# A long convolution contracted over 32 tokens in four row tiles, its filter held on the chip for all channels

**Profile.** The page is one execution under the profiler, slowest core; times in us unless marked ns, Lnnn a source line. Parts: engine busy times, 40 slices in busy tenths (PEclk is TensorE's granted clock), DMA queues, the critical chain, the costliest instruction groups (busy, mean ns, idle before and its releaser), DMA issues.

```text
span 1672.1 us, 31550 instructions
## 1 busy us (share of the span) xinstructions
PE 1520.6 (91%) x9964; PEld 1425.8 (85%) x9964; DVE 1174.8 (70%) x2406; ACT 1021.7 (61%) x2326; POOL 738.5 (44%) x891
## 2 busy tenths in 40 slices
PE   5199999999999999969999999999667777999998
PEld 4099999999999999968999999999666666888886
DVE  2368998989999999877777777777111115888887
ACT  0088887777777778766666666666000004777776
POOL 0012333232333332288666666664000005999996
PEclk9599999999999999979999999999899998999999
DMA  5854444444444444246655655654899997999996
GB/s 160 257 188 150 183 183 183 183 172 158 157 155 157 157 167 157 78 138 204 191 181 179 192 184 178 192 187 161 215 229 232 231 227 210 309 310 305 318 311 210
DMA packets 178491, 331.86 MB, mean 198 GB/s; under 512 B 12938, under 2 KB 83566, under 8 KB 176465
## 3 DMA queue, kind: packets, MB, share of 16 engines
q1 hardware_dynamic: 177617, 329.06, 62.2%
q10 hardware_dynamic: 768, 1.48, 0.4%
HBM read 223.17 MB, written 106.63 MB: 197 GB/s over the span
## 4 chain that ended last, share of the span: by engine, by line
PE 80%; DMA 12%; SPq 3%; DVE 2%; POOL 2%; issue 1%; ACT 1%; POOLq 0%; DVEq 0%; ACTq 0%
PE psum L1319 22%; PE psum L1295 17%; PE psum L1283 10%; PE psum L1298 10%; DMA src<-x_proj 9%; PE psum L1432 9%; PE psum L1448 4%; PE psum L1420 3%; PE psum L1336 2%; DMA band<-zeros 1%; PE psum L1384 1%; PE psum L1385 1%; POOL xn L685 1%; SPq L414 1%; SPq L383 1%
## 5 line engine op out<-in xcount | busy, mean ns | idle before, releaser
L1295 PE MATMUL psum<-wf_parts,xT_hi 128*128 128x388 f32 x1568 | 326.6, 350 | 0.8 <-ACT xT_hi L778 0.8
L685 POOL TENSOR_SCALAR xn<-hin 128x192 f32<-128x192 f32 x200 | 238.0, 1201 | 129.6 <-DMA hin<-h_tokens 129.3
L1295 PEld LDWEIGHTS psum<-wf_parts,xT_hi 128*128 128x128 f32 x1568 | 268.1, 190 | 1.2 <-ACT xT_hi L778 1.2
L1005 DVE TENSOR_TENSOR xT_lo<-psum,xT_hi 128x1024 fp32r<-128x1024 f32 x196 | 237.8, 1213 | 33.6 <-ACT xT_hi L778 33.5
L1283 PE MATMUL psum<-ident,patch 128*128 128x128 f32 x1568 | 205.6, 275 | 37.0 <-DVE patch L374 37.0
L778 ACT ACTIVATE xT_hi<-psum 128x1024 fp32r<-128x1024 f32 x196 | 200.9, 1025 | 57.5 <-PE psum L1283 57.5
L1283 PEld LDWEIGHTS psum<-ident,patch 128*128 128x128 f32 x1568 | 171.0, 141 | 39.6 <-issue 37.3
L1298 PE MATMUL psum<-wf_parts,xT_lo 128*128 128x194 f32 x1568 | 203.9, 272 | 0.0
L1298 PEld LDWEIGHTS psum<-wf_parts,xT_lo 128*128 128x128 f32 x1568 | 203.7, 192 | 0.0
L718 POOL TENSOR_TENSOR gy<-gy,Y 128x768 f32<-128x768 f32 x50 | 90.5, 1812 | 210.7 <-DVE coef L1168 210.2
L1432 PE MATMUL psum<-w_out_sb,sh 128*128 128x224 f32 (+1 forms) x800 | 167.9, 355 | 0.1
(11 more groups left out here) (163 smaller groups left out, 3404.5 us busy)
## 6 DMA issues: line engine op xcount, KB each, us to landing
band<-in_x SPq DMA_DIRECT2D x12, 6048.0 KB, 22.1
toep<-padded_filter SPq DMA_DIRECT2D x48, 540.8 KB
gates<-gate SPq DMA_DIRECT2D x50, 448.0 KB, 2.5
gy<-gates SPq DMA_DIRECT2D x50, 448.0 KB, 4.8
hin<-h_tokens SPq DMA_DIRECT2D x50, 390.0 KB, 3.9
hb<-h_tokens SPq DMA_DIRECT2D x50, 390.0 KB, 5.0
x_proj<-proj SPq DMA_DIRECT2D x100, 192.0 KB, 2.1
h_tokens<-htile SPq DMA_DIRECT2D x14, 1365.0 KB, 5.9
```

The costliest lines, as they stand in the source:

```text
L685: ins = nc.gpsimd.tensor_scalar(xn[s][:, q, 0:DIM], hin[s][:, q, 0:DIM], hin[s][:, q, DIM:DIM + 1], hin[s][:, q, DIM + 1:DIM + 2], ALU.sub ...
L1005: nc.vector.tensor_tensor(xT_lo[ww % 2][:, :, :].rearrange("p c b -> p (c b)"), ps[:, k:k + 2, :].rearrange("p k b -> p (k b)"), xT_hi[ww ...
L1295: nc.tensor.matmul(o, hi[:, c, :], wf_parts[:, c, :], start=(c == 0), stop=False)
```

**Timings so far.**

| | us |
|---|---|
| median of three runs | 1661.51 |
| the profiled execution: time / span | 1673.97 / 1672.1 |
| busy in the span: TensorE matmuls / weight loads | 1520.6 / 1425.8 |
| busy in the span: VectorE / ScalarE / GpSimd | 1174.8 / 1021.7 / 738.5 |

**Task.**

```python
x_proj, z_proj, v1, v2 = jnp.split(x @ w_in + b_in, 4, axis=-1)      # x: 128 x 197 x 192
filt = (sin(t * f / F) @ w_filt + b_filt).T                          # 192 x 197
conv = depthwise_conv1d(x_proj.transpose(0, 2, 1), filt[:, None, :], L // 2)[:, :, :L]
y = conv.transpose(0, 2, 1) * v1 * v2 * silu(z_proj)
return (y + x_short) @ w_out + b_out
```

**Change tried.** The projected tokens are stored by channel, as 32 rows by 7 steps by 128 images (token = 32 k + row), and a channel takes 32 partitions. A contraction over 197 tokens becomes seven products over 32 (the last over 5), each only for the output tokens that it can reach: 130, 162, 194, 197, 167, 135 and 103 columns. Four channels stand on the four quarters of the partitions, each writing a PSUM bank of its own, and the order of issue goes over the four channels inside each step. The shifted filter needs 32 rows and 228 columns for a channel, for all channels at once; it is loaded in 16 transfers among the batches of the projections. The tokens go through four buffers instead of two, a transfer for four channels, and the first four groups' transfers are issued ahead of the barrier. `Y` is laid out as two halves of 96 channels, copies wait for a whole group of eight channels, and the loops over groups are unrolled.

```diff
-TAP0 = 112
-TAP1 = NTOK - TAP0
-TAP1L = PTOK - TAP0
-HANK = TAP0 + NTOK
+ROWS = 32
+KTAPS = -(-NTOK // ROWS)
+TAP_N = [min(ROWS, NTOK - ROWS * k) for k in range(KTAPS)]
+TAP_T = [(max(0, SPAD - ROWS * k - (TAP_N[k] - 1)), min(NTOK, SPAD + NTOK - ROWS * k)) for k in range(KTAPS)]
+TAP_FIRST = next(k for k in range(KTAPS) if TAP_T[k] == (0, NTOK))
+TAP_ORDER = [TAP_FIRST] + [k for k in range(KTAPS) if k != TAP_FIRST]
+FILT0 = min(ROWS * k + TAP_T[k][0] for k in range(KTAPS))
+FILTN = max(ROWS * k + TAP_T[k][1] for k in range(KTAPS)) - FILT0
+NSLOT = 4
+YEARLY = 13
...
-    proj_scr = dram("x_proj", [PTOK, DIM, NIMG])
+    proj_scr = dram("x_proj", [DIM, ROWS, KTAPS, NIMG])
...
-    Y = r3.take("Y", [128, PTOK, DIM])
+    Y = r3.take("Y", [128, 2, PTOK, HALF])
...
+    early = Region(max(r2.at, big + 4 * PTOK * HALF))
+    toep_a = early.take("toep_a", [128, 2 * YEARLY, FILTN])
...
+    for s in range(NSLOT):
+        xin.append(r3.take(f"src{s}", [128, 2, KTAPS, 128]))
...
+    toep_b = r3.take("toep_b", [128, 2 * (NGROUP - YEARLY), FILTN])
...
+            def load_filter(n):
+                r, part = n % 4, n // 4
+                tile, g0 = ((toep_a, 0), (toep_b, YEARLY))[part // 2]
+                half = tile[:, :, :].shape[1] // 2
+                u0 = half * (part % 2)
+                shifted = bass.AP(tensor=filt_scr.tensor, offset=(HCG * (2 * g0 + u0) + r) * GPADW + FILT0,
+                                  ap=[[1, ROWS], [HCG * GPADW, half], [1, FILTN]])
+                sp.dma_start(tile[ROWS * r:ROWS * (r + 1), u0:u0 + half, :], shifted).then_inc(toep_loaded, 16)
...
-                        dst = proj_scr[bass.ds(QUAD * b, QUAD), hf * HALF:(hf + 1) * HALF, :]
-                        sp.dma_start(dst.rearrange("l d b -> d l b"), proj[p][:, hf, :, :]).then_inc(proj_stored[p], 16)
+                        p0, k = QUAD * b % ROWS, QUAD * b // ROWS
+                        sp.dma_start(proj_scr[hf * HALF:(hf + 1) * HALF, p0:p0 + QUAD, k, :], proj[p][:, hf, :, :]).then_inc(proj_stored[p], 16)
...
+            def load_tokens(g, u):
+
+                s, d0 = g % NSLOT, CG * g + HCG * u
+                sp.dma_start(xin[s][:, u, :, :].rearrange("p k b -> p (k b)"),
+                             proj_scr[d0:d0 + HCG, :, :, :].rearrange("d p k b -> (d p) (k b)")).then_inc(src_loaded[s][u], 16)
+
+            for i in range(NBATCH + 1):
+                step2(i, i % 2, i // 2, lambda d: 0 <= i - d < NBATCH)
+                n = i - LATE_STEPS - 3
+                if 0 <= n < 16:
+                    load_filter(n)
+            n = NBATCH // 2
             for s in range(2):
-                n = NBATCH // 2
+                sp.wait_ge(proj_stored[s], 32 * n)
+            for g in range(NSLOT):
+                for u in range(2):
+                    load_tokens(g, u)
...
-            for g in range(2):
-                for q in range(2):
-                    load_half(g, g, q)
-            with sp.Fori(0, NGROUP // 2 - 1) as j:
-                for s in range(2):
-                    for q in range(2):
-                        hold(sp, conv_in_psum, 4 * j + 2 * s + q + 1)
-                        load_half(2 * j + s + 2, s, q)
+            for g in range(NSLOT, NGROUP):
+                sp.wait_ge(conv_in_psum, g - NSLOT + 1)
+                for u in range(2):
+                    load_tokens(g, u)
...
-                    nc.tensor.matmul(o, src0[s][:, c, :], toep[s][:, c, 0:NTOK], start=True, stop=False)
-                    last = nc.tensor.matmul(o, src1[s][0:TAP1, c, :], toep[s][0:TAP1, c, TAP0:TAP0 + NTOK], start=False, stop=True)
...
+            def convolve(g):
+                s, slot = g % 2, g % NSLOT
+                tile, g0 = (toep_a, 0) if g < YEARLY else (toep_b, YEARLY)
+                wait(pe, conv_kept_act, g - 1)
+                wait(pe, conv_kept_dve, g - 1)
+                for u in range(2):
+                    pe.wait_ge(src_loaded[slot][u], 16 * (g // NSLOT + 1))
+                    for k in TAP_ORDER:
+                        t0, t1 = TAP_T[k]
+                        f0 = ROWS * k + t0 - FILT0
+                        for r in range(HCG):
+                            rows = slice(ROWS * r, ROWS * r + TAP_N[k])
+                            last = nc.tensor.matmul(ps[:, 4 * s + r, NTOK * u + t0:NTOK * u + t1], xin[slot][rows, u, k, :],
+                                                    tile[rows, 2 * (g - g0) + u, f0:f0 + t1 - t0],
+                                                    start=(k == TAP_ORDER[0]), stop=(k == TAP_ORDER[-1]))
+                last.then_inc(conv_in_psum, 1)
```

More of the change, by code:

```diff
@@ L207, in build @@
     r3 = Region(big)
-    Y = r3.take("Y", [128, PTOK, DIM])
+    Y = r3.take("Y", [128, 2, PTOK, HALF])
     after_y = r3.at
-    src0, src1, toep = [], [], []
-    for s in range(2):
[L212 to L216, removed]
+    early = Region(max(r2.at, big + 4 * PTOK * HALF))
+    toep_a = early.take("toep_a", [128, 2 * YEARLY, FILTN])
+    assert early.at <= after_y - 4 * (PTOK - NTOK) * HALF
+    xin = []
+    for s in range(NSLOT):
+        xin.append(r3.take(f"src{s}", [128, 2, KTAPS, 128]))
+        if s == 1:
+            slot1_end = r3.at
+    toep_b = r3.take("toep_b", [128, 2 * (NGROUP - YEARLY), FILTN])
     r4 = Region(after_y)
@@ L233, in build @@
     take_hb(0)
+    take_hb(1)
+    assert r4.at <= slot1_end
     take_gy(1)
-    take_hb(1)
-    assert r4.at <= slot0_end
     take_sh(1)
@@ L299, in build @@
     proj_stored = [S(f"proj_stored{s}") for s in range(2)]
-    taps_loaded = [[S(f"taps_loaded{s}{q}") for q in range(2)] for s in range(2)]
+    toep_loaded = S("toep_loaded")
+    src_loaded = [[S(f"src_loaded{s}{u}") for u in range(2)] for s in range(NSLOT)]
     conv_in_psum, conv_kept_act, conv_kept_dve, y_padded = (
@@ L447, in _ @@
                 .then_inc(pads_stored, 16)
+            for d0 in (0, HALF):
+                z = zeros[0:HALF, 0:128]
+                sp.dma_start(proj_scr[d0:d0 + HALF, PTOK - ROWS * (KTAPS - 1):ROWS, KTAPS - 1, :],
+                             bass.AP(tensor=z.tensor, offset=z.offset, ap=[z.ap[0], [0, ROWS * KTAPS - PTOK], [1, 128]]))\
+                    .then_inc(pads_stored, 16)
             sp.dma_start(short_scr[0:HALF, PTOK, :], zeros[0:HALF, 0:128]).then_inc(pads_stored, 16)
@@ L493, in _ @@
                 store_h(hh - 2, s)
-            sp.wait_ge(pads_stored, 48)
+            sp.wait_ge(pads_stored, 80)
             sp.wait_ge(cls_stored, 16)
@@ L518, in _ @@
             store_h(GRID - 2, 0)
+            def load_filter(n):
[6 more added lines that the diff above has]
+                sp.dma_start(tile[ROWS * r:ROWS * (r + 1), u0:u0 + half, :], shifted).then_inc(toep_loaded, 16)
             def step2(i, s, turn, on):
                 if on(-2):
-                    if not isinstance(i, int):
+                    if i == LATE_STEPS + 1:
                         for late in range(2):
@@ L539, in step2 @@
                     sp.dma_start(gate_scr[:, bass.ds(QUAD * b, QUAD), :], gate[p][:, :, :]).then_inc(gate_stored[p], 16)
-                if isinstance(i, int) and i == LATE_STEPS:
+                if i == LATE_STEPS:
                     store_h(GRID - 1, 1)
-            batches(sp, step2, 1)
-            for s in range(2):
-                n = NBATCH // 2
+            def load_tokens(g, u):
+                s, d0 = g % NSLOT, CG * g + HCG * u
+                sp.dma_start(xin[s][:, u, :, :].rearrange("p k b -> p (k b)"),
+                             proj_scr[d0:d0 + HCG, :, :, :].rearrange("d p k b -> (d p) (k b)")).then_inc(src_loaded[s][u], 16)
@@ L546, in _ @@
+            for i in range(NBATCH + 1):
[4 more added lines that the diff above has]
+            n = NBATCH // 2
+            for s in range(2):
+                sp.wait_ge(proj_stored[s], 32 * n)
+            for g in range(NSLOT):
+                for u in range(2):
+                    load_tokens(g, u)
+            for s in range(2):
                 sp.wait_ge(short_stored[s], 32 * n)
-                sp.wait_ge(proj_stored[s], 32 * n)
@@ L548, in _ @@
                 sp.wait_ge(gate_stored[s], 16 * n)
             leave(sp, 2)
[L552 to L558, removed]
@@ L593, in refill_gy @@
                 load_gy(i)
-            sp.wait_ge(conv_in_psum, 2 * (NGROUP - 1))
+            sp.wait_ge(conv_in_psum, NGROUP - 2)
             load_gy(0)
@@ L598, in _ @@
             load_sh(0)
-            load_gy(1)
             load_hb(1)
             leave(sp, 3)
+            load_gy(1)
             load_sh(1)
@@ L708, in _ @@
             leave(pool, 2)
-            nc.gpsimd.memset(Y[:, NTOK:PTOK, :], 0.0).then_inc(y_padded, 1)
+            nc.gpsimd.memset(Y[:, :, NTOK:PTOK, :], 0.0).then_inc(y_padded, 1)
             leave(pool, 3)
@@ L717, in gated @@
                 pool.wait_ge(gy_loaded[s], 16 * (i // GYS + 1))
-                nc.gpsimd.tensor_tensor(gy[s][:, :, 0:DIM], gy[s][:, :, 0:DIM], Y[:, QUAD * i:QUAD * i + QUAD, :], ALU.mult)\
```

(23 more changed lines are left out.)

**Predicted.** It took DMA to bound the convolution before and TensorE after. The stage going from 198 to 133 us saves 65, the early start some 8 more: 1661.5 - 73 = 1588 us, range 1550 to 1680.

**Outcome.** Faster: a run takes 5.5% less time than it did.

The changed kernel takes 1568.44 us (median of four runs, 1566.95 to 1570.5), the kernel before 1658.12 us beside it (median of four runs with the three of before, 1653.17 to 1668.87): ratio 0.9452, 95% interval 0.94 to 0.9503. The profiled execution after took 1569.01 us, its span is 1567.0 us.

The account below looks back on a forecast made before the run.

Parts of the forecast that it names:

- What bounds the stage: Convolution: DMA bounds it before (share 1.00, 198 us); after, tokens need 76 to 96 us and TensorE sets the end.
- How far the row tiles overlap: Convolution products: 399 us without overlap, 100 us with four row tiles fully side by side; three of four taken, 133 us.
- The strongest other side: Convolution: two records share a tile, only two overlap, 200 us (kernel 1655); no overlap 1855; slower by over 1% 0.20.
- The early start: Convolution's start: first loads leave ahead of the barrier, first product 15 us sooner, some 8 us counted in the sum.
- The base of the sum: Whole kernel: convolution stage of 198 us before the change, with the savings taken off 1661.5 us.

**Why the prediction was right.**

The prediction said 1588 us with a range of 1550 to 1680, faster. The kernel took 1568.44 us, 89.7 us less than before.

**Main cause.** The convolution was held by its transfers, more than half of them filter windows that were read again for every channel with 112 shifted copies. The change keeps a compact filter on the chip, and row tiles make TensorE short enough to use the room. Both are needed. With the windows' refills left out of the old kernel it took 1604.2 us, 56.0 us less than before: TensorE, with products over 112 and 85 tokens, was then busy 119.0 of 120 us. The row tiles bring the remaining 35.8 us. And with transfers of the old windows' size put back beside the row tiles (to DRAM, where nothing reads them) the kernel took 1660.3 us, as before, TensorE busy 29.9 of 40 us.

**What bounds the stage: right.** The prediction read a DMA share of 1.00 as the bound and TensorE as the next. After the change the share is 0.70 in the middle of the stage, TensorE is busy 39.0 of 40 us, and the products no longer wait for `src` (59.9 us before).

**How far the row tiles overlap: right in kind, too small in size.** The prediction took three tiles of four at work and 133 us for the stage. First product to last copy took 96.5 us. It priced a channel at 1.81 us for its columns and 0.27 us for 19 ns more on each record, divided by three. The trace has four records starting together and the next four after two cycles a column: 3.80 us for eight channels, where the columns alone on four tiles are 8 x 4,352 / 4 / 2.4 GHz = 3.63 us. The 19 ns a record all but vanished (a pack of four records costs some 3 ns more than its columns) and the divisor was 3.8. This term alone was 37 us too large.

**The strongest other side: did not happen as told.** The prediction feared that the two records of one product, on one tile, would hold the queue so that only two tiles overlap (1655 us). The start stamps show four at a time. The fear has a true core: with the order of issue turned to one channel after the other, 1.2 tiles were at work instead of 3.8 and the kernel took 2050.1 us. It is the order over the four channels inside each step that gives the overlap.

**The early start: wrong.** The step was "the first product, which came 23 us after the gate piece, can come 15 us sooner", 8 us in the sum. It took the end of the chain's first long wait for tokens (1185.41 + 13.48 us) for the stage's first product; the timeline has that at 1185.91, 9.95 us behind the gate. After the change it came 9.50 us behind. The eight transfers ahead of the barrier kept SyncE from reaching it: with them moved behind it the barrier opened 3.0 us sooner and the kernel took 1561.8 us, 6.7 us less. Some 2.3 us of that are short pauses of TensorE in mid-stage that this run did not have; their cause is open. A chain of waits tells what released the end, not when a stage began.

**The base of the sum.** The stage's length came from a profiled execution of 1673.97 us and was taken off a median of 1661.51. Between the two profiled executions 105.1 us went; between the medians 89.7. So the overlap term (37 us too little saved) was partly covered by the early start (7.5 too much) and by this mismatch (some 15). That the forecast came within 20 us owes something to luck: with the overlap right and nothing else, it would have been some 17 us too low. The surplus lies in the convolution itself: outside the stretch from last gate to tail, the profiled executions of the kernel before, the changed one and the four variants agree within 5 us (1456.1 to 1461.0), so at the median the stage before lasted an estimated 14 us less than the trace shows.

**What to carry to other kernels.**

Before giving TensorE a faster form, leave the suspected transfers out and see what the stage then costs, and put them back beside the new form: the two together say what each half is worth. With contractions over 32 partitions, issue neighbours on different row tiles, as here with a PSUM bank each; then count columns only, two cycles for each of the two records of a float32 product, and divide by nearly four. Transfers issued ahead of a barrier by the engine that must join it delay everybody: eight of them held it for 3.0 us here. A profiled execution that is slower than the median carries its surplus in some stage; find out in which before a stage's length is taken from it.

**What the runs showed of the hardware.**

One row tile at a time kept TensorE at 1.2 GHz. With the order of issue turned, so that all steps of one channel, on one row tile, come before the next channel's (2050.1 us), matmuls were busy 100.00 of every 100 us for half a millisecond, and the granted clock was 0.50; with four tiles at work it was 1.00. It had fallen around the barrier and did not rise again before the tail. In the changed kernel it fell there too, and rose while its first group's products ran. The Trainium skill (TensorE: Matmul & The Clock Gate, Part 1, what is actually happening) has a busy array go to the full clock after a short time; this run does not agree, and the measurement decides.

Four row tiles came out at 3.8 times one tile, in cycles of its own columns (4,352 against 1,140 a channel), and at 3.2 times what was measured with one tile after the other (3,600 cycles, at the lower clock). The Trainium skill (TensorE: Matmul & The Clock Gate, Part 3, measured speedup) gives 3.07 for 512 columns; here, with 103 to 197 columns and two records for each product, more was reached.

Where the row tile changes, start stamps need not follow the order of issue. With one channel after the other, the next channel's first record started ahead of the last three of the channel before, at all 191 edges.

The copies from PSUM to `Y` of 788 values became slower with the new layout: 827 ns on ScalarE and 979 on VectorE before, 1,614 and 1,615 on average after. With one tile at a time, where TensorE writes little, the durations of VectorE's copies were (minimum, median, maximum):

```profile
L1184 DVE COPY Y<-psum x24: 1471/1528/1678, 1208.5 to 1760.5; 128x788 f32<-128x788 f32 x24
```

So at least 490 ns are not TensorE's doing. The reads from PSUM are in the same order as before. What changed is the writing: four neighbouring values before, now pairs 16 bytes apart, and a step of 384 bytes instead of 768 from token to token. The Trainium skill (SBUF — State Buffer, Specifications) says that SBUF has lines of 16 bytes and that each access to another line pays; that would fit, but no run here separates it. It cost nothing on the path, since a group's products take 3.80 us, except behind the last group.
